# A graph layer's edge loop on one core: lots of four edge tiles gathered once, and the spread of the shift in three bf16 parts

## The chip, the cores and the metric

One core of one Trainium2 chip runs the whole layer in one launch. The metric is the device time of a run in microseconds (us), lower is better. Engines: PE (TensorE: matmuls, with their weight loads listed apart as PEld), DVE (VectorE), ACT (ScalarE), POOL (GpSimd, which also writes the descriptors of every gather), SP (SyncE, which only starts transfers and waits).

## The reference, cut to what matters

```
N = 6250 nodes, D = 256, 8 heads of 32, 100000 edges (src, dst), sorted by dst;
dst = min(6250 * uniform^2, ...)            # low destinations are common, high ones rare
xn = layernorm(x)
h = xn @ W; a_src, a_dst = per-head sums of h * att_src, h * att_dst
e = leaky_relu(a_src[src] + a_dst[dst]); alpha = exp(e - max_dst e) / sum_dst(...)
gnn = segment_sum(alpha * h[src], dst) + bias
mix = linear attention of xn (phi = elu + 1; kv = phi(k)^T v, ksum = sum phi(k); q kv / (q ksum)) @ wo + bo
x1 = x + gnn + mix
out = x1 + mixture of 2 of 8 experts over layernorm(x1), with its own layernorm
```

## The kernel before, in words

Nodes are in 49 blocks of 128 (NT = 49). Four phases follow each other. **Setup**: x is loaded and normalised, xn is turned on PE and multiplied by W; the rows h with a_src (264 numbers, ROW) go to a DRAM table; a_dst and a per-node upper bound of the logit (the shift) stay in SBUF (`aa`). A plan of steps is computed on the chip: the edges, sorted by dst, are cut into tiles of 128 (ET = 784 with padding), and a step is a pair (edge tile, node block). The step goes to the next tile unless the tile ends in a later block; then it goes to the next block with the same tile. That gives 784 + 48 = 832 steps.

**Edge loop**: 52 bodies of 16 steps, written as four quads of four steps each, so 208 quads. For each quad:

- POOL gathers the four tiles' source rows, one indirect DMA of 128 rows each (`gathers`, line 596) into a ring of 16 tiles. It gathers for every step, so a tile that meets two blocks is gathered twice.
- ACT makes the one-hot matrices: edge by node (`one_hot_far`, line 707, and line 717) for summing, node by edge (lines 714 and 720) for spreading; it makes p from the logits (`p_of`), copies four indices for the gathers (`stage`, line 733) and starts the load of the next destinations (`load_dlr`).
- PE spreads a_dst and the shift to the edges (`spread_ad`, line 966: four float32 matmuls of 16 columns) and sums up the weighed rows (`sum_up`, line 976: four float32 matmuls of 264 columns, each into a PSUM bank of its own).
- DVE forms the logits (lines 1333, 1336, 1339), multiplies the gathered rows by p in place (`weigh`, line 1311) and adds each of the four sums to `acc` (line 1321, four adds per quad).

PE's order is `sum_up(q+1)`, `spread_ad(q+3)`, a hook; DVE's is score and adds, a hook, `weigh(q+2)`.

**Hooks**: the linear attention rides in the bodies. Bodies 0 to 25 hold its first half (`kv_h0` lines 985 and 987, `kv_h2` lines 997 and 1002, one pair of node blocks per body; line 1002 sums phi(k) by matmuls of one column, line 1355 adds them), body 25 its turning point (`m_stage`). Bodies 26 to 51 hold its second half (`att_h0` line 1034, `att_h1` 1042, `att_h2` 1051, `att_h3` 1060 and 1062).

**After the loop**: x1, its statistics and the experts; none of this is touched by the change.

```
pool.wait_ge(idx_staged, 4 * i + j // QUAD + 1)          # gathers: the indices are staged
pool.wait_ge(summed, 4 * i + j // QUAD + 1)              # and the ring's tiles are free
...
pe.wait_ge(added[t], q + 4 if t < QUAD - 1 else q + 5)   # sum_up: the bank of tile t is free
```

Of the kernel before, what the change touches and what calls it, by code (L numbers as in the profile page):

```python
# [23 lines left out]
I32 = mybir.dt.int32  # L24
# [29 lines left out]
STEPS = ET + NT - 1  # L54
BODIES = STEPS // BODY
SC = -(-STEPS // P)
SW = SC * P
WHOLE = EDGES // P
NB = NT - 1
CH = 112  # L60
CL = EP // CH
SUMS = (0, 1, 3, 4)
AD_AT = 448
P_AT = AD_AT - QUAD * HEADS
# [13 lines left out]
assert STEPS == BODIES * BODY and NT % 16 == 1 and BODIES >= 2 * PAIRS + 4 and CL % 16 == 0  # L78


def gps_layer(nc, x, src, dst, gW, g_as, g_ad, g_bias, wq, bq, wk, bk, wv, bv, wo, bo, Wr, br, W1, b1, W2, b2,
              gamma, beta, out, table, src_pad, dst_pad, asrc_tab, smax_tab, xn_d, xa_d, dst_rows, spread):
    with ExitStack() as ctx:
# [15 lines left out]
        aav = aa[:].rearrange("p (n k) -> p n k", k=24)  # L99
        ident = sb("ident", [P, P])  # L100
        iota_f = sb("iota_f", [P, P])
        ones = sb("ones", [P, P])
        zeros = sb("zeros", [P, D])
# [13 lines left out]
        brow_aa = sb("brow_aa", [1, SW], I32)  # L117
        brow_acc = sb("brow_acc", [1, SW], I32)
        dl = sb("dl", [P, SW])
        srci = sb("srci", [P, SW], I32)  # L120
        idx = sb("idx", [P, BODY], I32)
# [12 lines left out]
        def area(size, parts=P, ints=False):  # L134
# [8 lines left out]
        before, stepk, moved = area(WHOLE, NB), area(SW, NB), area(SW, NB)  # L143
# [4 lines left out]
        rows_i = area(2 * SW, ints=True).rearrange("p (k c e) -> p k c e", k=2, c=SC)  # L148
        rows_f = area(2 * SW).rearrange("p (k c e) -> p k c e", k=2, c=SC)

# [5 lines left out]
        assert at[0] >= 128 + BODY * ROW + 40 * P + BODY * P // 2 + 5 * QUAD * HEADS  # L156
# [7 lines left out]
        gath = area(BODY * ROW).rearrange("p (t f) -> p t f", f=ROW)  # L164
        at[0] = 16 * HW
        oh = [area(QUAD * P).rearrange("p (t d) -> p t d", t=QUAD) for _ in range(4)]
        oht = [area(QUAD * P).rearrange("p (t e) -> p t e", t=QUAD) for _ in range(2)]
        away = [area(QUAD * P).rearrange("p (t d) -> p t d", t=QUAD) for _ in range(2)]
# [3 lines left out]
        ev = area(QUAD * HEADS).rearrange("p (t k) -> p t k", t=QUAD)  # L172
        kxs = area(2 * D).rearrange("p (c n) -> p c n", c=C)
        ea, ph, qn = area(2 * D), area(2 * D), area(2 * D)
        xg = area(2 * D).rearrange("p (t f) -> p t f", f=D)
# [24 lines left out]
        const, ld, pads, padded, wts, wg_in, att_in = (sem(n) for n in ("const", "ld", "pads", "padded", "weights", "wg_in", "att_in"))  # L200
# [11 lines left out]
        zeroed, ksum_zero, parts_made, gb_in = sem("zeroed"), sem("ksum_zero"), sem("parts_made"), sem("gb_in")  # L212
        idx_staged, oh_made, oht_made, ad_made, eu_made, eu_pos, p_made, den_put, weighed, summed = (
            sem(n) for n in ("idx_staged", "oh_made", "oht_made", "ad_made", "eu_made", "eu_pos", "p_made",
                             "den_put", "weighed", "summed"))
        added = [sem(f"added{t}") for t in range(QUAD)]
        et_made, el_made, away_made, dlr_used, ksum_added, dlb_made, dst_rows_out = (
            sem(n) for n in ("et_made", "el_made", "away_made", "dlr_used", "ksum_added", "dlb_made", "dst_rows_out"))
        dlr_in = [sem(f"dlr_in{j}") for j in range(4)]
        got = [sem(f"gathered{i}") for i in range(BODY)]  # L220
# [30 lines left out]
        def exact_maxima_pool(pool):  # L251
# [3 lines left out]
            pool.wait_ge(gen_pool, 1)  # L255
            pool.dma_start(i_src, src_flat.rearrange("(p j) -> p j", j=CL)).then_inc(gen_dma, 16)
# [108 lines left out]

        def p_bank(j):

            return bank[2 if j % 2 == 0 else 7][:, P_AT:P_AT + QUAD * HEADS].rearrange("p (t k) -> p t k", t=QUAD)

# [6 lines left out]
        def _(sp):  # L376
# [15 lines left out]
            with nc.allow_non_contiguous_dma(reason="the last destination of each edge tile"):  # L392
                sp.dma_start(ld_i, dst[0:WHOLE * P].rearrange("(t e) -> e t", e=P)[P - 1:P, :]).then_inc(ld, 16)
            load_x(3)
            load_x(4)
            for k, (a, b) in enumerate(((src, src_pad), (dst, dst_pad))):
                flat = b.rearrange("t e -> (t e)")
                sp.dma_start(flat[0:EDGES].rearrange("(a b) -> a b", a=32), a.rearrange("(a b) -> a b", a=32)).then_inc(padded, 16)
                if k == 0:
                    sp.wait_ge(pads, 2)  # L400
                sp.dma_start(flat[EDGES:EP].rearrange("(a b) -> a b", a=1), pad_i[:, k, :]).then_inc(padded, 16)
# [8 lines left out]
            with nc.allow_non_contiguous_dma(reason="256 numbers"):  # L410
                sp.dma_start(bqs[:], bq.rearrange("(c p) -> p c", p=P)).then_inc(wts, 16)
            for t, w in ((gam, gamma), (bet, beta)):
                sp.dma_start(t[:], w.rearrange("(a f) -> a f", a=1).broadcast_to([P, D])).then_inc(gb_in, 16)
# [26 lines left out]
            def kv(r, w=2):  # L440
                sp.wait_ge(g_made, r + 1)
                if w == 2:
                    sp.dma_start(xg[:, :, 0:D], rows_of(xn_d, 2 * r, 2)).then_inc(xg_in, 16)
                else:
                    sp.dma_start(xg[:, 0, 0:D], xn_d[(NT - 1) * P:NP, :]).then_inc(xg_in, 16)

            def att(r, w=2):
                sp.wait_ge(xo_made, r + 1)
                if w == 2:
                    sp.dma_start(xr, rows_of(x, 2 * r, 2)).then_inc(xr_in, 16)  # L450
                else:
                    sp.dma_start(xr[0:LAST, 0, :], x[(NT - 1) * P:N, :]).then_inc(xr_in, 16)

            with sp.Fori(0, PAIRS) as r:
                kv(r)
            kv(PAIRS, 1)
            with sp.Fori(0, PAIRS) as r:
                att(r)
            att(PAIRS, 1)
# [31 lines left out]
        def _(pool):  # L491
# [16 lines left out]
            link(pool.memset(ones[:], 1.0))  # L508
            pool.memset(pad_i[:, 0, :], 0).then_inc(pads, 1)
# [14 lines left out]
            link(pool.iota(stepk, [[1, SW]], base=0, channel_multiplier=0, allow_small_or_imprecise_dtypes=True))  # L524
# [24 lines left out]
            def row_gathers(k, t, cs):  # L549
                for c in cs:  # L550
                    pool.indirect_dma_start(out=rows_i[:, 1 - k, c, :], out_offset=None, in_=t[:, :],  # L551
                                            in_offset=bass.IndirectOffsetOnAxis(ap=tcol_i[:, c:c + 1], axis=0)).then_inc(rows_got, 16)
# [7 lines left out]
            keep(1)  # L560
            deviation(5)
# [9 lines left out]
            pool.wait_ge(padded, 64)  # L571
            keep(4)
            row_gathers(0, dst_pad, range(0, 4))
            deviation(7)
            keep(5)
            row_gathers(0, dst_pad, range(4, SC))
            deviation(8)
            keep(6)
            row_gathers(1, src_pad, range(0, 4))
            keep(7)  # L580
            row_gathers(1, src_pad, range(4, SC))
            for g in range(8, QUADS + 1):
                keep(g)
# [5 lines left out]
            def gathers(i, quads=range(4)):  # L589
                for j in [QUAD * k + t for k in quads for t in range(QUAD)]:  # L590
                    if j % QUAD == 0:
                        pool.wait_ge(idx_staged, 4 * i + j // QUAD + 1)
                        if not isinstance(i, int):
                            pool.wait_ge(summed, 4 * i + j // QUAD + 1)
                        settle(pool)                  
                    pool.indirect_dma_start(out=gath[:, j, :], out_offset=None, in_=table[:, :],  # L596
                                            in_offset=bass.IndirectOffsetOnAxis(ap=idx[:, j:j + 1], axis=0)).then_inc(got[j], 16)

            pool.wait_ge(aa_kept, QUADS + 1)
            gathers(0, range(2))  # L600
# [5 lines left out]
            gathers(0, range(2, 4))  # L606

            with pool.Fori(1, BODIES) as i:
                gathers(i)
# [45 lines left out]
        def _(act):  # L655
# [14 lines left out]
            def zero(g):  # L670
                act.wait_ge(xn_stored[g % 3], 16 * (g // 3 + 1))
                if g < 6:
                    act.copy(accx[:, 8 * g:8 * g + 8, :], zeros[:].unsqueeze(1).broadcast_to([P, 8, D])).then_inc(zeroed, 1)
# [18 lines left out]
            act.wait_ge(srci_made, 1)  # L692
            act.copy(idx[:], srci[:, 0:BODY]).then_inc(idx_staged, 4)
            zero(5)
            zero(6)

            def load_dlr(q, j):

                act.wait_ge(dlr_used, q + 1)
# [3 lines left out]
            def one_hot_far(q):  # L703

                act.wait_ge(oh_made, q + 1)
# [4 lines left out]
            def one_hots(q, j, u):  # L710

                act.wait_ge(dlr_in[j % 4], 16 * u + 16)
                act.wait_ge(oht_made, q + 1)
                act.activation(away[0], dlr[:, QUAD * (j % 4):QUAD * (j % 4) + QUAD, :], ACT.Abs, bias=place[:], scale=-1.0).then_inc(dlr_used, 1)  # L714
                act.wait_ge(away_made, q + 1)
                act.wait_ge(summed, q + 1)
                act.activation(oh[j % 4], away[1], ACT.Relu, bias=ones[:, 0:1], scale=-1.0).then_inc(oh_made, 1)  # L717
                act.wait_ge(dlr_used, q + 1 + 4)
                act.wait_ge(ad_made, q + 1)
                act.activation(oht[j % 2], away[0], ACT.Relu, bias=ones[:, 0:1], scale=-1.0).then_inc(oht_made, 1)  # L720
# [881 lines left out]
```

## Time and profile before

| | us |
|---|---|
| median of 3 runs | 1579.24 (1576.74 to 1588.39) |
| the profiled execution | 1574.23 |
| its span | 1572.4 |
| first gather of the edge loop issued | 90.5 |
| last add of the edge loop ended | 1162.5 |
| mean granted clock of PE, share of full speed | 0.904 |

The span is cut at the first gather and the last add: 90.5 us of setup, 1072.0 us of edge loop, 409.9 us of what follows. The granted clock is 1.00 when PE runs at 2.4 GHz throughout, and 0.50 at 1.2 GHz. The profile's busy times of PE contain stretches at either level.

### The profile page before, as it was taken

To read this page: it belongs to the slowest core of one execution; us is meant where nothing else is said; L and a number is where in the kernel's file an instruction comes from. 1 tells how busy PE (TensorE), PEld (TensorE's weight loads), DVE (VectorE), ACT (ScalarE), POOL (GpSimd) and SP (SyncE) were. 2 spreads that over 40 slices of the span, in tenths; PEclk is the share of its full clock that TensorE was granted. 3 is DMA by queue.
4 is the path that set the end of the run, shared out by engine and by line. 5 is a ranking of instruction groups with operands and counts; after the bars stand their busy time and mean duration, and the time that the engine had idled before them with its cause. 6 is when DMAs were issued, how large, how long until landed. Compare 5 with 4: busy or idle time off the path is not lost.

```text
span 1572.4 us, 29242 instructions
## 1 busy us (share of the span) xinstructions
PE 1414.5 (90%) x6481; PEld 1082.3 (69%) x6482; DVE 977.1 (62%) x2574; ACT 998.8 (64%) x2754; POOL 977.8 (62%) x1095
## 2 busy tenths in 40 slices
PE   8868898989889998888999999999967999999998
PEld 6646776777777776677877777777733567566665
DVE  7546766667666766677768677677788424333242
ACT  3677877778777877688778778778737221211211
POOL 4757777777777777677777777777757323323231
PEclk9978999889898988899789789788889999999999
DMA  9845555555555555455555555555510200000000
GB/s 273 292 136 142 150 147 145 146 146 149 147 146 147 149 144 143 110 147 149 141 143 150 135 145 147 141 144 146 141 39 1 71 17 20 20 17 23 13 23 19
DMA packets 118173, 184.93 MB, mean 118 GB/s; under 512 B 23034, under 2 KB 91262, under 8 KB 118110
## 3 DMA queue, kind: packets, MB, share of 16 engines
q0 software_dynamic: 40384, 113.43, 27.7%
q1 hardware_dynamic: 47806, 43.86, 8.9%
q10 hardware_dynamic: 29952, 27.28, 7.5%
q8 instruction: 13, 0.21, 0.1%
q14 instruction: 18, 0.15, 0.0%
HBM read 164.81 MB, written 20.48 MB: 118 GB/s over the span
## 4 chain that ended last, share of the span: by engine, by line
PE 69%; DMA 11%; DVE 10%; issue 5%; POOL 4%; DVEq 1%; ACT 0%; SPq 0%; POOLq 0%
PE bank L976 23%; PE bank L1155 11%; PE bank L1165 11%; DMA work<-table,idx 10%; PE bank L966 8%; PE bank L997 4%; PE bank L1062 4%; DVE acc L1321 3%; PE bank L1034 3%; PE bank L987 2%; POOL work L596 1%; PE bank L1002 1%; DVE work L1458 1%; POOL work L551 1%; DVE acc L1451 1%
## 5 line engine op out<-in xcount | busy, mean ns | idle before, releaser
L596 POOL DMA_INDIRECT work<-table,idx x832 | 786.4, 945 | 279.0 <-issue 267.2
L976 PE MATMUL bank<-work 128*128 128x264 f32 x1664 | 499.5, 448 | 102.7 <-DVE acc L1321 97.3
L976 PEld LDWEIGHTS bank<-work 128*128 128x128 f32 x1664 | 311.4, 209 | 234.7 <-issue 109.8
L1321 DVE TENSOR_TENSOR acc<-acc,bank 128x264 f32 x832 | 356.9, 429 | 42.1 <-PE bank L976 0.9
L707 ACT ACTIVATE work<-iota_f,dl 128x128 f32<-128x128 f32 x832 | 263.4, 389 | 1.1 <-issue 1.1
L966 PEld LDWEIGHTS bank<-aa,work 128*128 128x128 f32 x1664 | 249.4, 215 | 20.9 <-issue 2.1
L1311 DVE TENSOR_TENSOR work<-work,bank 128x1024 f32<-128x1024 f32 x208 | 251.0, 1207 | 2.3 <-ACT bank L727 2.3
L855 ACT ACTIVATE work<-bank,work 128x512 f32<-128x512 f32 (+1 forms) x104 | 68.8, 661 | 268.4 <-PE bank L1155 268.0
L966 PE MATMUL bank<-aa,work 128*128 x1664 | 225.8, 269 | 0.8 <-ACT work L720 0.8
L1333 DVE TENSOR_TENSOR work<-work,bank 128x32 f32<-128x32 f32 x208 | 38.9, 187 | 231.0 <-PE bank L966 136.7
L725 ACT ACTIVATE work<-work 128x32 f32<-128x32 f32 x208 | 47.3, 227 | 212.0 <-DVE work L1339 211.6
L1155 PE MATMUL bank<-xT,work 128*128 (+1 forms) x416 | 172.0, 572 | 0.7 <-DVE work L1528 0.7
L1165 PE MATMUL bank<-work 128*128 128x256 f32 (+1 forms) x784 | 171.9, 378 | 0.0
L1165 PEld LDWEIGHTS bank<-work 128*128 128x128 f32 (+1 forms) x784 | 147.8, 189 | 26.9 <-issue 5.7
L714 ACT ACTIVATE work<-work,place 128x512 f32<-128x512 bf16 x208 | 149.2, 717 | 0.0
L717 ACT ACTIVATE work<-work,ones 128x512 f32<-128x512 f32 x208 | 147.0, 707 | 0.7 <-PEq L951 0.7
L720 ACT ACTIVATE work<-work,ones 128x512 f32<-128x512 f32 x208 | 146.9, 706 | 0.0
L640 POOL TENSOR_TENSOR work<-work,half 128x1 f32<-128x1 f32 x49 | 35.3, 721 | 172.9 <-DVE work L1556 169.2
L1155 PEld LDWEIGHTS bank<-xT,work 128*128 128x128 f32 x416 | 77.2, 192 | 88.4 <-issue 87.7
L1549 DVE TENSOR_TENSOR work<-bank,work 128x256 f32<-128x256 f32 x49 | 20.8, 425 | 163.7 <-PE bank L1165 163.2
L634 POOL TENSOR_TENSOR work<-work 128x256 f32<-128x256 f32 x49 | 35.7, 729 | 78.9 <-DVE work L1541 78.9
L1062 PE MATMUL bank<-m_sb,work 128*128 128x256 f32 x196 | 66.7, 479 | 0.0
(215 smaller groups left out, 1544.9 us busy)
## 6 DMA issues: line engine op xcount, KB each, us to landing
work<-dst_rows ACTq DMA_DIRECT2D x208, 128.0 KB, 3.4
work<-table,idx POOLq DMA_INDIRECT x832, 3.0
table<-work SPq DMA_DIRECT2D x12, 528.0 KB, 5.7
xn_d<-acc SPq DMA_DIRECT2D x6, 1024.0 KB, 7.4
work<-xn_d SPq DMA_DIRECT2D x24, 256.0 KB, 3.3
work<-in_x_dram SPq DMA_DIRECT2D x24, 256.0 KB
out_dram<-work SPq DMA_DIRECT2D x48, 128.0 KB, 1.7
acc<-in_x_dram SPq DMA_DIRECT2D x4, 1024.0 KB, 12.1
```

The costliest lines, as they stand in the source:

```text
L596: pool.indirect_dma_start(out=gath[:, j, :], out_offset=None, in_=table[:, :], in_offset=bass.IndirectOffsetOnAxis(ap=idx[:, j:j + 1], axi ...
L707: last = act.activation(away[1][:, t, :], iota_f[:], ACT.Abs, bias=dl[:, bass.ds(QUAD * q + t, 1)], scale=-1.0)
L714: act.activation(away[0], dlr[:, QUAD * (j % 4):QUAD * (j % 4) + QUAD, :], ACT.Abs, bias=place[:], scale=-1.0).then_inc(dlr_used, 1)
L717: act.activation(oh[j % 4], away[1], ACT.Relu, bias=ones[:, 0:1], scale=-1.0).then_inc(oh_made, 1)
L720: act.activation(oht[j % 2], away[0], ACT.Relu, bias=ones[:, 0:1], scale=-1.0).then_inc(oht_made, 1)
L966: last = pe.matmul(bank[2 if j % 2 == 0 else 7][:, o:o + 16], oht[j % 2][:, t, :], aa[:, 8:][:, bass.ds(b[t], 16)], start=True, stop=True)
L976: last = pe.matmul(bank[SUMS[t]][:, 0:ROW], oh[j % 4][:, t, :], gath[:, 4 * (j % 4) + t, :], start=True, stop=True)
L1062: last = pe.matmul(o, qn[:, m * 2 * P + t * P:m * 2 * P + t * P + P], m_sb[:, m, :], start=False, stop=(m == C - 1))
L1155: last = pe.matmul(bank[k % 4][:, 0:n], w1s[:, e, c, j * P:j * P + P], xTv[:, c, bass.ds(4 * P * g, n)], start=(c == 0), stop=(c == C - 1))
L1165: last = pe.matmul(bank[4 + t][0:min(P, n - t * P), 0:D], hT[:, k, t * P:min(t * P + P, n)], w2s[:, k, :], start=(k == 0), stop=(k == EJ - 1))
L1311: dve.tensor_mul(h, h, p_bank(j).unsqueeze(3).broadcast_to([P, QUAD, HEADS, FH])).then_inc(weighed, 1)
L1321: dve.tensor_add(sums, sums, bank[SUMS[t]][:, 0:ROW]).then_inc(added[t], 1)
```

## The change

- A **lot** is four edge tiles (512 edges). A step is now a pair (lot, block), and all four tiles of the lot meet that block: 196 lots + 48 = 244 steps. The loop has 61 bodies of 4 steps.
- A lot is **gathered once**: 784 gathers. It lies in one of four slots (`SLOTS`) and is read in every step that uses it, so `weigh` writes to a tile of its own (`wgt`, two of them). SP hands lots over: it waits for the last weigh of a lot and tells POOL (`lot_free`), waits for a lot's four gathers and tells DVE (`arrived`), and stages 16 indices with a small DMA. The numbers waited for come from tables on the chip (`lot_in`, `lot_out`).
- `sum_up` accumulates its four matmuls in **one PSUM bank** (two in turn); DVE makes one add per step.
- `spread_ad`: a_dst and the shift are split into three bf16 parts whose sum is exact; each tile takes three bf16 matmuls of 16 columns accumulated in PSUM, 12 per step. The split costs DVE five more operations in the setup.
- The node-by-edge one-hot moves from ACT (two operations of 512) to DVE: one comparison, bf16 in and out (`one_hot_of_dst`).
- The sum of phi(k) comes from a column of ones beside xn: line 1002's matmuls and line 1355's add go; `kv_h2` has 257 columns.
- The starts of the hooks' loads move from SP to ACT (`kv_in`, `att_in_`); `stage` leaves ACT.
- The attention's second half is spread thinner: three bodies of every four have it, and the last three bodies have none.
- Setup: the sources are read straight instead of gathered by POOL (14 gathers of 128 rows become 8), and the turning of the rows leaves the middle of PE's projection loop for its end.

```diff
-STEPS = ET + NT - 1
-BODIES = STEPS // BODY
+NQ = ET // QUAD
+STEPS = NQ + NB
+BODIES = STEPS // 4
+SLOTS = 4
+LOT = QUAD * ROW
-SUMS = (0, 1, 3, 4)
+SUMS = (0, 1)
...
+            def lots(g, h, more=True):
+                last = counts_of(sp, lot_out, 4 * g - 4, 4, STEPS)
+                for j in range(4):
+                    sp.wait_ge(weighed, last[j])
+                    sp.sem_inc(lot_free, 1)
+                    sp.wait_ge(got[(j + 2) % 4], QUAD * 16 * g + (QUAD * 16 if j >= 2 else 0))
+                    sp.sem_inc(arrived, 1)
+                    if j == 1 and more:
+                        stage(g + 1, 1 - h)
...
-                        pool.wait_ge(idx_staged, 4 * i + j // QUAD + 1)
-                            pool.wait_ge(summed, 4 * i + j // QUAD + 1)
+                    pool.wait_ge(idx_in[h], ...)
+                        pool.wait_ge(lot_free, 4 * (g if isinstance(g, int) else g[0]) + j - 3)
...
-                act.activation(away[0], dlr[...], ACT.Abs, bias=place[:], scale=-1.0).then_inc(dlr_used, 1)
-                act.activation(oht[j % 2], away[0], ACT.Relu, bias=ones[:, 0:1], scale=-1.0).then_inc(oht_made, 1)
...
                 for t in range(QUAD):
-                    last = pe.matmul(..., oht[j % 2][:, t, :], aa[:, 8:][:, bass.ds(b[t], 16)], start=True, stop=True)
+                    for k in range(3):
+                        last = pe.matmul(ads_bank(j)[:, t, :], oht[j % 2][:, t, :], parts[:, 16 * k:][:, bass.ds(b, 16)], start=(k == 0), stop=(k == 2))
...
             def sum_up(q, j):
+                if after(q, 2):
+                    pe.wait_ge(added, q - 1)
                 for t in range(QUAD):
-                    pe.wait_ge(added[t], q + 4 if t < QUAD - 1 else q + 5)
-                    last = pe.matmul(bank[SUMS[t]][:, 0:ROW], oh[j % 4][:, t, :], gath[:, 4 * (j % 4) + t, :], start=True, stop=True)
+                    last = pe.matmul(bank[SUMS[j % 2]][:, 0:ROW], oh[j % 4][:, t, :], wgt[j % 2][:, t, :], start=(t == 0), stop=(t == QUAD - 1))
...
+            def one_hot_of_dst(q, j, u):
+                dve.wait_ge(dlr_in[j % 4], 16 * u + 16)
+                if after(q, 2):
+                    dve.wait_ge(ad_made, q - 1)
+                dve.tensor_scalar(oht[j % 2], dlr[:, QUAD * (j % 4):QUAD * (j % 4) + QUAD, :], place[:], None, ALU.is_equal).then_inc(oht_made, 1)
+            def add(q, j, b):
+                dve.wait_ge(summed, q + 1)
+                sums = acc[:, bass.ds(b, ROW)]
+                dve.tensor_add(sums, sums, bank[SUMS[j % 2]][:, 0:ROW]).then_inc(added, 1)
...
+            with pe.Fori(0, PAIRS // 3 - 1) as u:
+                for v in range(3):
+                    body(A + 1 + 4 * u + v, att(3 * u + 1 + v))
+                body(A + 4 + 4 * u, {})
```

## Rows read from the trace of the kernel before

**Rows 1.** Chain of waits, 400 to 445 us: start, length, what.
```profile
399.96 1.82 PE bank L997 x8
401.78 0.79 PE bank L1002 x8
402.57 1.89 PE bank L976 x8
404.45 0.80 PE bank L966 x8
405.25 0.12 PE bank L985
405.37 0.86 PE bank L987 x4
...
429.83 0.95 POOL work L596
430.77 0.30 issue
```

**Rows 2.** Two stretches of the loop: busy time per engine, granted clock, DMA.
```profile
90.00:615.00 525.00, 460.00 (x2264) 368.34 (x2263) 346.70 (x867) 416.78 (x1213) 393.21 (x416) 0.88 0.57 146
650.00:1150.00 500.00, 465.93 (x2309) 385.34 (x2308) 370.27 (x913) 406.37 (x1202) 371.06 (x393) 0.87 0.55 143
```

**Rows 3.** Groups by line: busy, mean ns | idle before, and releaser.
```profile
L596 POOL DMA_INDIRECT work<-table,idx x832 | 786.4, 945 | 279.0 <-issue 267.2 <-ACT idx L733 6.7 <-DMA table<-work 4.5
...
L1321 DVE TENSOR_TENSOR acc<-acc,bank 128x264 f32 x832 | 356.9, 429 | 42.1 <-PE bank L976 0.9
L707 ACT ACTIVATE work<-iota_f,dl 128x128 f32<-128x128 f32 x832 | 263.4, 389 | 1.1 <-issue 1.1
L1311 DVE TENSOR_TENSOR work<-work,bank 128x1024 f32<-128x1024 f32 x208 | 251.0, 1207 | 2.3 <-ACT bank L727 2.3
...
L714 ACT ACTIVATE work<-work,place 128x512 f32<-128x512 bf16 x208 | 149.2, 717 | 0.0
...
L1333 DVE TENSOR_TENSOR work<-work,bank 128x32 f32<-128x32 f32 x208 | 38.9, 187 | 231.0 <-PE bank L966 136.7 <-DMA work<-table,idx 94.2
```

**Rows 4.** Timeline, 799 to 835 us, in the attention's second half.
```profile
804.18 0.63 PE L1051 MATMUL bank<-ident,work 128*128 128x128 f32 x4
...
807.39 3.16 PE L976 MATMUL bank<-work 128*128 128x264 f32 x8 [2.57 <-DVE acc L1321]
...
813.61 3.87 PE L976 MATMUL bank<-work 128*128 128x264 f32 x8
...
817.27 1.73 PE L966 MATMUL bank<-aa,work 128*128 x8
...
824.85 1.97 PE L1034 MATMUL bank<-xT,wqs 128*128 x8
...
833.17 1.06 PE L1042 MATMUL bank<-kb,work 128*128 128x8 f32 x8
```

**Rows 5.** Timeline of the setup, 44 to 95 us.
```profile
58.20 2.76 DVE L1202 TENSOR_SCALAR acc<-acc,work 128x256 f32<-128x256 f32 x8 [2.85 <-POOL work L516]
58.54 1.04 POOL L551 DMA_INDIRECT work<-dst_pad,work  x1 [0.18 <-issue]
...
76.38 1.76 PE L906 MATMUL bank<-ident,work 128*128 128x128 f32 x7 [6.92 <-DVE work L1259]
...
90.46 0.97 POOL L596 DMA_INDIRECT work<-table,idx  x1 [4.51 <-DMA table<-work]
...
92.57 0.57 DVE L1291 TENSOR_TENSOR work<-work,aa 128x392 f32<-128x392 f32 x1 [1.19 <-issue]
```

**Rows 6.** Timeline at the turning point and at the loop's end.
```profile
640.49 0.94 POOL L596 DMA_INDIRECT work<-table,idx  x1 [5.64 <-issue]
...
1150.44 0.95 POOL L596 DMA_INDIRECT work<-table,idx  x1 [0.30 <-issue]
...
1160.39 2.11 DVE L1321 TENSOR_TENSOR acc<-acc,bank 128x264 f32 x4 [0.90 <-PE bank L976]
```

More of the change, by code:

```diff
@@ L438, in _, with stage @@
                 sp.wait_ge(xn_stored[k], 16 * (2 + (k == 0)))
[L440 to L459, printed above, removed]
+            def stage(g, h):
+                sp.dma_start(idx[:, BODY * h:BODY * h + BODY], srci[:, bass.ds(BODY * g, BODY)]).then_inc(idx_in[h], 16)
+            def lots(g, h, more=True):
[7 more added lines that the diff above has]
+                        stage(g + 1, 1 - h)
+            sp.wait_ge(src_padded, 32)
+            sp.wait_ge(srci_made, 1)
+            stage(0, 0)
+            stage(1, 1)
+            for j in range(2):
+                sp.wait_ge(got[j], QUAD * 16)
+                sp.sem_inc(arrived, 1)
+            with sp.Fori(0, NG16 // 2 - 1) as u:
+                lots(2 * u + 1, 1)
+                lots(2 * u + 2, 0)
+            lots(NG16 - 2, 1)
+            lots(NG16 - 1, 0, more=False)
+            for j in range(2, 4):
+                sp.wait_ge(got[j], QUAD * 16 * NG16)
+                sp.sem_inc(arrived, 1)
             picks = []
@@ L605, in _ @@
             pool.sem_inc(sm_ready, 1)
-            gathers(0, range(2, 4))
-            with pool.Fori(1, BODIES) as i:
-                gathers(i)
+            gathers(0, 0, range(2, 4))
+            with pool.Fori(0, NG16 // 2) as u:
+                gathers((2 * u + 1, u), 1)
+                gathers((2 * u + 2, u + 1), 0)
             def add_xa(g):
@@ L760, in att_h1, with body @@
                          rq[:, 0:w * HEADS].unsqueeze(2).broadcast_to([P, w * HEADS, FH])).then_inc(rqx_made, 1)
-            def body(i, early, late, left=2):
+            def body(i, early, late):
                 for j in range(4):
@@ L1303, in _ @@
-            dve.sem_inc(ksum_added, 2)
+            then(dve.scalar_tensor_tensor(out=aav[:, :, 16:24], in0=sm, scalar=SLOPE, in1=sm, op0=ALU.mult, op1=ALU.max))
+            left = aav[:, :, 8:24]
+            for k in range(3):
+                cast = dve.tensor_copy(partv[:, :, 16 * k:16 * k + 16], left)
+                if k < 2:
+                    then(cast)
+                    then(dve.tensor_sub(left, left, partv[:, :, 16 * k:16 * k + 16]))
+            cast.then_inc(shift_ready, 1)
+            dve.wait_ge(zeroed, 7)
@@ L1359, in m_stage @@
                 dve.wait_ge(g_made, PAIRS + 2)
-                dve.wait_ge(ksum_added, PAIRS + 1 + 2)
-                then(dve.tensor_copy(kvg, bank[6][:].rearrange("p (m f) -> p m f", m=C)))
+                for m in range(C):
+                    dve.tensor_copy(ksum[:, m:m + 1], bank[KV[m]][:, D:D + 1])
+                    last = dve.tensor_copy(kvg[:, m, :], bank[KV[m]][:, 0:D])
+                then(last)
                 for m in range(C):
```

495 lines of the change are left out of this document (271 added, 224 removed).

## The prediction

> **What bounds the kernel now.** I cut the span at the loop's first gather (90.5 us) and its last add (1162.5): 1072 us of loop between 90.5 and 409.9 us that the change hardly touches. Inside the loop I read the groups by line first, then the chain, then the timeline, to find who never rests. POOL looks idle a quarter of the time, but look at what ends its pauses: of 279 us before gathers, 267 are "issue", nothing that anybody else owes it, and the one-time wait for the table and ACT's index copy come to 11 [rows 3]. The chain shows the beat: 0.95 us of gather, 0.30 us of issue [rows 1]. So a gather costs POOL 1.25 us, a quad 5.0, and 832 of them 1040 of the 1072 us. POOL is the bound in both halves; the rest is 5.6 us at the turning point [rows 6], little stops, and the 11 us from the last gather to the last add [rows 6].
>
> PE is close behind. At the full clock a quad's `sum_up` takes 1.89 us, `spread_ad` 0.80, and a pair of node blocks adds 0.98 twice for `kv_h0`, 1.82 and 0.79 for `kv_h2` [rows 1], together 15.3 us of a 20.0 us body. In the second half a pair costs 1.97 + 0.63 + 1.06 [rows 4] and two times the 0.98 for `att_h3`, whose matmuls have the shapes of `kv_h0`, so 5.6, and the body 16.4. PE isn't at the full clock, though: its mean is 0.88 and 0.87 of it in the two halves [rows 2]. In the low stretches `sum_up` takes 3.87 us and `spread_ad` 1.73 [rows 4]; such a stretch follows a pause like the 2.57 us ahead of the `sum_up` at 807.39 [rows 4]. DVE is named there, but DVE itself waits for gathered rows, 94.2 us ahead of line 1333 in all [rows 3]. With 16.4 / 0.87 = 18.9 us of a 20 us body, PE has little room left. This is what the sum turns on.
>
> **The lots on POOL.** The number of lots in each stretch comes from the reference's sorted destinations by the kernel's own rule: block 0 has some 28 lots, block 47 two. The first 104 steps (bodies 0 to 25) use 93 lots, the last 140 steps (bodies 26 to 60) 102 or 103. A lot is four gathers, 5.0 us [rows 1]. POOL then needs 93 x 5.0 = 465 us in the first part (520 before) and 515 in the second (520 before). The 48 gathers saved are worth 60 us, nearly all in the first part, where early bodies still take four lots.
>
> **PE per step.** `sum_up` has the same four matmuls, 1.89 us. Its waits for DVE's adds go (four per quad before, now one against two banks that alternate). `spread_ad` becomes 12 bf16 matmuls of 16 columns; the trace has none. From above: 0.80 us for eight float32 pieces, each with a weight load [rows 1], 0.10 each, so 1.2 us. From below: the bf16 matmul of 256 columns takes 0.12 us with its load [rows 1], and 256 columns at 2.4 GHz are 0.107 of it, so hardly 0.02 each, 0.24 in all; it can't be negative, as 12 instructions are still issued. I take the middle, 0.7, which saves 0.1 per step. The Trainium skill (TensorE: Matmul & The Clock Gate, Back-to-back issue gap) puts the floor of a small matmul at 25 ns, or about 62 when the sequencer decodes it, which would make 0.3 to 0.75 us; the sum stays with 0.7.
>
> A step is then 2.6 us of PE. A body of the first part is 4 x 2.59 + 1.96 + 1.82 = 14.1 us (line 1002's 0.79 goes; the 257th column is nothing). Against it POOL has 465 / 26 = 17.9. At a clock of 0.88 PE needs 16.0. The first part stays POOL's.
>
> **The second part.** Here 35 bodies stand where 26 did, 25 of them with a pair. PE at the full clock: 25 x (10.4 + 5.6) = 400. In the ten bodies without a pair DVE is longer than PE's 2.6: three small operations of 0.19, one add 0.43, `weigh` 1.21 [rows 3], the new comparison, and 0.45 of waiting for ACT's p (two small operations, the nearest row is DVE's 0.19), together 2.95, 11.8 per body, 118. The comparison of 512 bf16 isn't in the trace; a small operation is 0.19 and one of 1024 is 1.21 [rows 3], and I take 0.3. Sum 518 us at the full clock, against 515 of POOL. Neither hides in the other completely. Four slots let POOL run three lots, 15 us, ahead, which evens out three bodies with a pair (16 us of PE, about 15 of POOL) and one without (11.8 against 15). What matters is the clock c. With pauses for gathers as now it would be 0.87; with a PE that is always fed, near 1. I take 0.92, between the two: 518 / 0.92 = 563 us. The turning point costs 10 more (5.6 us of POOL stopped there before [rows 6], and PE has DVE's copies to wait for).
>
> **ACT and DVE.** ACT loses the two operations of 0.7 us [rows 3] and the index copy per step. It keeps four of 0.39 [rows 3], one of 0.7 and three small ones: about 2.9 us per step, and 0.6 for hooks, under any step here (4.1 to 4.5). Its new DMA starts go behind that same work; the loads they start are needed a body later, so I cost them at nothing. If that cover went, an issue and its landing would be a few us per pair, on `kv_h2`. DVE loses three adds of 0.43 per step [rows 3] and gains 0.3: 11.8 us per body plus 2.5 of hooks, under 16. The chain from `spread_ad` to `weigh` (logits, p, product) is about 3 us and has a whole step of PE to hide in. Behind DVE's wait for `arrived` stand its comparison and `weigh`; PE waits for both. Where the rows come late that wait is what today's wait for the gathers is; the relay through SP adds between nothing and the 0.30 us that POOL's own issue takes [rows 1], and not to POOL.
>
> **Setup.** PE stood 6.9 us in the middle of its projections for the gathered rows [rows 5]; they are now turned at the end. The table is complete that much earlier, and the first gather waited for nothing else (4.51 us for the table's store [rows 5]). That is worth at most 9 us, the pause and some 2 of turning, and at least nothing, if SP's index DMA eats it; I take 7. The split adds five DVE operations of twice the size of one with 0.57 us [rows 5], 4 to 5 us before the first `spread_ad`, while POOL gathers the first lots. First gather at 83.5 instead of 90.5.
>
> **The sum**, on the profiled execution (span 1572.4, 1.8 around it): 83.5 + 465 + 563 + 10 + 409.9 = 1531.4 us of span, 1533 with what lies around, 41 us less than its 1574.2. The tail of 11 us is in the 563, since the last three bodies run on lots that are already there. The median of the runs was 5 us above the profiled one, so the forecast is 1538. Less than 1% either way, 16 us, is about what a measurement of this kernel can't tell from no change.
>
> **Rivals.** (1) PE is fed and the clock recovers: c = 0.98, 529 us for the second part, 1499 on the profiled execution, 1504 as a median. For it: matmuls fill a larger share of each step. Against it: the early bodies of the second part still need 13 lots in 16 steps, 65 us of POOL for 60 of PE.
>
> (2) The comparison on DVE stops POOL. If each holds POOL up for its own 0.3 us, that is 104 x 0.3 = 31 us in the first part and about half of 140 x 0.3 = 42 in the second, 52 in all: 1590. Eight DVE scalar operations in a row took 2.76 us at 58.20, and the gather that began among them took 1.04 us instead of 0.94 [rows 5], so a hold-up of 0.1 at most: 17 us, 1555. The Trainium skill (SBUF — State Buffer, Who interferes with whom) speaks for the higher price: a scalar operation of DVE from SBUF to SBUF may take the port pair that it shares with GpSimd, and the gather's descriptors are then not written until it ends. The operation of [rows 5] may not have been in that mode, so the trace doesn't refute it.
>
> (3) Slower: PE sets the second part at a low clock. In a low stretch every term of a step is doubled, and with PE as the bound nothing hides that. Break-even: 968.4 + 518 / c = 1572.4, so c = 0.86, hardly under today's 0.87 [rows 2]. At c = 0.80 the second part takes 647, and the kernel 1618, 1623 as a median. For it: the loop now has 244 steps and 140 of them, not 104, in the second half; the low level lasted on in the trace though PE was busy from 807.39 to the `spread_ad` at 817.27 [rows 4].
>
> (4) It doesn't do what it says: the relay over SP (weighed, then got, in turn, in one queue) frees slots late, so that POOL rests between lots. A slot is free 4 us after its rows land, and POOL comes back to it after 15 us; at 0.25 us per lot lost all the same, 49 us, 1587. Nothing in the trace speaks for it.
>
> **Chances.** Forecast 0.5, rival 1 0.2, rival 2 0.12, rival 3 0.1, rival 4 0.08. The range has to hold 8 in 10: from 1498, a little under rival 1 (its floor is POOL's 515 us, 1490), to 1586 (a clock of 0.85 in the second part, or most of rival 2 or 4). Faster by over 1% (under 1563): the forecast down to a clock of 0.88, rival 1 and a share of 2, 0.70; within 1%: 0.17; slower by over 1%: rival 3 and the far end of 4, 0.13.
>
> **What would show it.** In the profile after: gathers still 1.25 us apart almost without stops up to the turning point, which comes 83.5 + 465 = 548 us into the span (the loop's half was at 630); 784 of them; in the second part, POOL stopping for free slots while PE never waits for rows; granted clock above 0.87 there; the group of `spread_ad` near 0.06 us apart per matmul; the comparison near 0.3 us; gathers no longer than 0.95 us beside it. The first gather near 83.5. It would be wrong if the comparison or the gathers beside it are longer, if PE pauses for `weigh` rather than for gathers (then DVE's or ACT's chain is the bound, not the work), or if the low stretches of the clock stay as many.

## The result, and the profile after

| | before | after |
|---|---|---|
| median | 1577.58 us (7 runs) | 1597.01 us (7 runs, 1595.15 to 1600.91) |
| the profiled execution's span | 1572.4 | 1595.2 |
| first gather | 90.5 | 83.35 |
| last add ended | 1162.5 | 1184.6 |
| after the last add | 409.9 | 410.6 |

The ratio is 1.012 [1.010, 1.015]: the kernel is 1.2% slower, where I had forecast 1538 us, 2.6% faster, and a range that ended at 1586. Against the predicted span of 1531.4 the measured one is 63.8 us longer. The setup is right to 0.15 us, what follows the loop to 0.7; the 63 us lie in the loop.

The lines of the setup and of the loop's end, from the timeline of the changed kernel (start, length, what, and the idle time before with its releaser), stand against [rows 5, 6]:

```profile
83.35 1.04 POOL L650 DMA_INDIRECT work<-table,idx  x1 [4.97 <-DMA idx<-srci]
...
88.45 1.22 POOL L650 DMA_INDIRECT work<-table,idx  x1 [0.31 <-issue]
...
89.98 1.31 POOL L650 DMA_INDIRECT work<-table,idx  x1 [0.30 <-issue]
...
1168.33 0.95 POOL L650 DMA_INDIRECT work<-table,idx  x1 [0.30 <-issue]
...
1184.15 0.43 DVE L1428 TENSOR_TENSOR acc<-acc,bank 128x264 f32 x1 [2.51 <-PE bank L1057]
```

Then the groups, against [rows 3]. Look at the fourth: 286 us idle before DVE's add (before, 42), and half of that has "issue" as its releaser, so nobody owed DVE anything.

```profile
L650 POOL DMA_INDIRECT work<-table,idx x784 | 743.8, 949 | 347.1 <-issue 262.8 <-SPq L494 79.4 <-DMA idx<-srci 5.0
L1057 PE MATMUL bank<-work 128*128 128x264 f32 x1952 | 567.9, 441 | 233.8 <-DVE work L1421 227.3 <-issue 4.2 <-DVE acc L1428 2.1
...
L1421 DVE TENSOR_TENSOR work<-work,bank 128x1024 f32<-128x1024 f32 x244 | 297.6, 1220 | 62.9 <-ACT bank L775 61.3
...
L1428 DVE TENSOR_TENSOR acc<-acc,bank 128x264 f32 x244 | 103.9, 426 | 286.5 <-issue 145.6 <-PE bank L1057 140.4
L1405 DVE TENSOR_SCALAR work<-work,place 128x512 bf16<-128x512 bf16 x244 | 88.7, 364 | 0.0
```

Two stretches of 100 us with POOL's busy time and count alone (the granted clock behind it), and under them those of [rows 2]. POOL keeps its beat of 80 gathers per 100 us in the first part, as forecast (368 by 548 us, where I had 372), and is down to 63 in the second.

```profile
300.00:400.00 100.00, 75.62 (x81) 0.87 0.55 151
...
800.00:900.00 100.00, 59.79 (x63) 0.89 0.50 127
...
90.00:615.00 525.00, 408.17 (x2802) 326.31 (x2803) 298.14 (x730) 318.21 (x1006) 389.47 (x411) 0.88 0.55 148
650.00:1150.00 500.00, 391.60 (x2882) 321.65 (x2881) 317.59 (x789) 314.53 (x1013) 313.03 (x331) 0.91 0.50 131
```

So POOL isn't the bound there, and PE (392 of 500 us busy) isn't at work all the time either. The chain of waits shows what holds them up. These are its lines at the head of a body in the second part; the operations of [rows 1] have their counterparts here: `sum_up` L1057, `spread_ad` L1047. "DVEq" is DVE's sequencer, the part of the engine that reads instructions and holds registers.

```profile
859.93 0.88 PE bank L1139 x4
...
861.37 0.35 DVEq L381
861.73 0.10 DVE work L1421
861.86 0.97 DVEq L391
862.93 0.31 DVEq L387
863.28 0.19 DVEq L387
863.65 0.30 DVEq L387
...
865.42 0.19 DVEq L387
866.12 0.18 issue
866.30 0.19 DVE work L1410
...
867.65 1.23 DVE work L1421
868.88 0.23 issue
869.11 3.65 PE bank L1057 x8
872.76 0.29 PE bank L1047 x12
873.05 1.88 PE bank L1057 x8
```

Read it from the top. At 861.37 DVE's sequencer starts to load the numbers of the body's four steps: four blocks (L381, 0.35 us), four slots (L391, 0.97), and then the four lot numbers of `counts_of` (L387), each by a load of its own, 0.31, with a register operation of 0.19 and a bounds check behind it, 0.72 us from one to the next. The last ends at 865.6. Only one `weigh` lies beside all that, from 861.65 to 862.86. The add ahead of the scores starts at 865.96 after 3.10 us without work, PE gets its product at 869.11, and its `sum_up` then takes 3.65 us, not 1.88: it runs at the low level, 1.2 GHz, as the one after a pause does in [rows 4]. That isn't the only time: 47 of the 244 `sum_up` of the changed kernel take over 3 us, and 43 of them are, like this one, the first behind the loads at the head of a body. DVEq is 10% of the whole chain.

Before, the same sequencer had one load of 16 values per body, which ran beside a `weigh` (both start at 103.9 us); it stood nowhere in the chain. All instances of each line, min/median/max in ns, before:

```profile
L362 DVEq TENSOR_LOAD <-brow_acc x52: 1096/1102/1126, 103.9 to 1146.3; - x52
```

and after:

```profile
L387 DVEq FUSED_REGOPS  x397: 57/190/190, 91.9 to 1174.8; - x199
...
L387 DVEq TENSOR_LOAD <-lot_in x244: 297/307/326, 91.6 to 1174.4; - x122
...
L391 DVEq TENSOR_LOAD <-lot_at x62: 524/964/1008, 91.0 to 1172.9; - x62
...
L381 DVEq TENSOR_LOAD <-brow_acc x61: 352/357/367, 101.6 to 1172.5; - x61
```

The Trainium skill (DMA: Bandwidth & Descriptors, Latency and other measured facts) gives such a load a floor of about 600 ns. Here the trace differs for two of the four: 307 ns for one value and 357 for four lie below it; the other load of four, 964, and that of sixteen, 1102, lie above.

### The profile page after: what moved, and what is told of

Its sections match the earlier page's. It is cut to its first block, busy times and chain, and to the rows that moved or that the text cites. A ratio compares the mean times of both kernels' runs of the same rounds, so it can differ in the third digit from the quotient of the medians.

```text
span 1595.2 us, 32952 instructions
## 1 busy us (share of the span) xinstructions
PE 1308.6 (82%) x7840; PEld 996.2 (62%) x7841; DVE 895.2 (56%) x2354; ACT 827.8 (52%) x2419; POOL 929.5 (58%) x1043
## 4 chain that ended last, share of the span: by engine, by line
PE 53%; DVE 13%; issue 11%; DVEq 10%; ACT 4%; POOL 4%; DMA 4%; ACTq 1%; SPq 1%; POOLq 0%
PE bank L1057 19%; PE bank L1239 10%; PE bank L1249 10%; DVEq L387 5%; DVE work L1421 5%; POOL work L650 4%; DMA work<-table,idx 3%; PE bank L1139 3%; DVEq L391 2%; PE bank L1079 2%; PE bank L961 2%; PE bank L1047 2%; PE bank L1068 1%; ACT work L773 1%; ACT work L759 1%
## 5 line engine op out<-in xcount | busy, mean ns | idle before, releaser
L1057 PE MATMUL bank<-work 128*128 128x264 f32 x1952 | 567.9, 441 | 233.8 <-DVE work L1421 227.3
L1057 PEld LDWEIGHTS bank<-work 128*128 128x128 f32 x1952 | 408.1, 216 | 328.7 <-issue 212.3
L759 ACT ACTIVATE work<-iota_f,dl 128x128 f32<-128x128 f32 x976 | 312.0, 392 | 54.3 <-issue 22.8
L1428 DVE TENSOR_TENSOR acc<-acc,bank 128x264 f32 x244 | 103.9, 426 | 286.5 <-issue 145.6
L767 ACT ACTIVATE work<-work,ones 128x512 f32<-128x512 f32 x244 | 172.5, 707 | 0.1
L1047 PEld LDWEIGHTS bank<-parts,work 128*128 128x128 bf16 x2928 | 112.9, 98 | 46.9 <-issue 10.2
L1047 PE MATMUL bank<-parts,work 128*128 x2928 | 111.0, 170 | 0.0
L1405 DVE TENSOR_SCALAR work<-work,place 128x512 bf16<-128x512 bf16 x244 | 88.7, 364 | 0.0
L1079 PE MATMUL bank<-work 128*128 128x257 f32 (+1 forms) x196 | 56.2, 434 | 0.0
L775 ACT ACTIVATE bank<-work 128x32 f32<-128x32 f32 x244 | 49.1, 201 | 7.8
```

Of the source, the lines that this page charges most:

```text
L759: last = act.activation(away[1][:, t, :], iota_f[:], ACT.Abs, bias=dl[:, bass.ds(QUAD * q + t, 1)], scale=-1.0)
L1047: last = pe.matmul(ads_bank(j)[:, t, :], oht[j % 2][:, t, :], parts[:, 16 * k:][:, bass.ds(b, 16)], start=(k == 0), stop=(k == 2))
L1057: last = pe.matmul(bank[SUMS[j % 2]][:, 0:ROW], oh[j % 4][:, t, :], wgt[j % 2][:, t, :], start=(t == 0), stop=(t == QUAD - 1))
L1079: last = pe.matmul(bank[KV[m]][:, 0:D + 1], ph[0:k, t * D + m * P:t * D + m * P + P], xg[0:k, t, :], start=False, stop=(w == 1))
L1405: dve.tensor_scalar(oht[j % 2], dlr[:, QUAD * (j % 4):QUAD * (j % 4) + QUAD, :], place[:], None, ALU.is_equal).then_inc(oht_made, 1)
L1428: dve.tensor_add(sums, sums, bank[SUMS[j % 2]][:, 0:ROW]).then_inc(added, 1)
```

## The experiments

Theory D: DVE's register loads at the head of the body stop DVE, and behind it PE. Rival S: the relay on SP does it (SP loads four numbers of its own in `lots`, and POOL's idle time names `SPq L494`). Theory P: PE at a low clock is the bound. In the following, `counts_multi` loads all the numbers by one instruction without checks, as `lots_of` does, and takes the larger of each and 1. Line numbers of the experiments are up to 20 higher.

**e1: DVE's lot numbers by one load.**

```diff
-  ..., counts_of(dve, lot_in, 4 * i + 2, n, NQ)
+  ..., counts_multi(mybir.EngineType.DVE, lot_in, 4 * i + 2, n, NQ)
```

> DVE reads its four lot counts of a body (lot_in) with one load instruction and a max with 1, in place of four loads with an assertion each. Nothing of the computation changes. Theory D (DVE's own register loads at the head of each body, 4.4 us from 861.3 to 865.7 in the profile after, stand on the path of the second part, while POOL hides them in the first): some 2.5 us less for each of the 35 bodies from body 26 on, up to 87 us, until POOL's 515 us or PE sets that part: 1510 to 1545. Theory S (SP's own loads, which delay the slot that it hands to POOL): no change, 1590 to 1600. Theory P (PE at a low clock is the bound): no change, 1590 to 1600.

Measured 1504.88 us, ratio to before 0.952 [0.946, 0.958]. The one edit takes 92 us away, more than expected (the range began at 1510). `sum_up` takes over 3 us in 25 steps, where it was 47.

**e2: SP's numbers by one load**, DVE's as in the change.

```diff
-  last = counts_of(sp, lot_out, 4 * g - 4, 4, STEPS)
+  last = counts_multi(mybir.EngineType.SP, lot_out, 4 * g - 4, 4, STEPS)
```

> SP reads its four counts (lot_out) with one load in place of four; DVE stays as in the kernel after. Theory D: within 8 us of 1597. Theory S (POOL waited 79 us for SP's word that a slot is free, since SP spends 2.5 us in loads per four lots): 25 groups of lots in the second part at 2 us each, 40 to 50 us less, 1547 to 1557. Theory P: 1597.

Measured 1594.64 us, 1.011 [1.006, 1.015], the changed kernel's time. So SP's loads aren't the cause, and POOL still waits 79 us for SP. These waits are DVE's lateness handed on, since SP waits for `weigh`: in e1, where SP's part is untouched, they are 28 us.

**e4: both edits.**

> Both DVE and SP read their counts with one load each. Theory D: the same as with DVE alone, 1510 to 1545, and if SP's loads begin to matter once DVE is quick, up to 10 us less. Theory S: as with SP alone. Theory P: 1597.

Measured 1504.42 us, 0.951 [0.947, 0.955]: e1's time again.

**e3: DVE's four single loads twice.**

```diff
+  counts_of(dve, lot_in, 4 * i + 2, n, NQ)
```

Nothing uses the second set.

> DVE reads its four lot counts a second time in every body, and leaves the second set unused. Theory D: 2.9 us more for each of 35 bodies, 100 us, and between 0 and 40 us more in the first part, where the slack behind POOL is 2 to 4 us a body: 1695 to 1740. Theory S and theory P: at most 10 us more, 1597 to 1607.

Measured 1771.92 us, 1.120 [1.115, 1.125]: 175 us more than the changed kernel, and above the range expected. 61 bodies at 4 x 0.72 = 2.88 us are 176, but that the sums agree doesn't mean that each body pays its 2.88. Cut at the start of the 104th add, the last one of body 25 (635.4 us here, 579.8 in the changed kernel), the first part pays 56 us, where 26 bodies have 75 of loads, and the second 121, where 35 bodies have 101. So POOL's cover in the first part was nearly used up by the first four. That the second part pays more than its loads goes with the clock: 0.81 there for 0.91, and a `sum_up` of over 3 us in 71 steps for 47.

**e10: the same loads at other places.** The number and kind of DVE's loads are those of the changed kernel, but one stands ahead of each step's add instead of all four at the head.

```diff
+  if there(q + 2):
+      lots_in[j] = counts_of(dve, lot_in, 4 * i + 2 + j, 1, NQ)[0]
   add(q, j, b[j])
```

> Base: the changed kernel (1597 us). DVE's four single loads with bounds check stay, 0.72 us each, but one stands ahead of each step's add, behind the weigh of the step before (1.21 us), instead of all four at the head of the body. Theory D1 (a load's sequencer work runs beside the instruction that the engine is still executing, so only what is longer than that shows: the pile of four at one place was the fault): 1500 to 1530. Rival D2 (a load is paid wherever it stands, since DVE's sequencer reaches it only when the engine is about to run dry): 1580 to 1600.

Measured 1503.16 us, 0.955 [0.951, 0.959]. This is the sharpest run of the study: no load is removed, and 94 us go. DVE's timeline of e10, at the head of a body (first two lines) and one step on:

```profile
869.79 1.21 DVE L1421 TENSOR_TENSOR work<-work,bank 128x1024 f32<-128x1024 f32 x1
872.30 0.43 DVE L1428 TENSOR_TENSOR acc<-acc,bank 128x264 f32 x1 [1.30 <-issue]
...
874.00 1.22 DVE L1421 TENSOR_TENSOR work<-work,bank 128x1024 f32<-128x1024 f32 x1 [0.20 <-ACT bank L775]
875.13 0.42 DVE L1428 TENSOR_TENSOR acc<-acc,bank 128x264 f32 x1
```

At the head the add comes 1.30 us after the `weigh` (three loads are still there, L381, L391 and one L387). At the next step the 0.72 of a load is nowhere: the sequencer does it from 874.0 to 874.7, while the engine is in its `weigh` of 1.22. In the changed kernel the same pair reads:

```profile
861.65 1.21 DVE L1421 TENSOR_TENSOR work<-work,bank 128x1024 f32<-128x1024 f32 x1
865.96 0.43 DVE L1428 TENSOR_TENSOR acc<-acc,bank 128x264 f32 x1 [3.10 <-issue]
```

A load runs beside the instruction in front of it; what is longer than that is idle time. The Trainium skill (Perfetto Trace Analysis, DVE / Act Engine Instruction) describes the ground for it: the sequencer pushes an instruction into a wait queue and is then free to decode the next. The trace agrees: a load of 0.72 us beside a `weigh` of 1.22 leaves no idle time ahead of the add at 875.13.

**e5: all twelve numbers of a body in one load**, from a table laid out for it; DVE writes it in the setup by three small operations.

```diff
-  b = blocks_of(..., brow_acc, ROW, 4 * i, 4)
-  at, lots_in = lots_of(...), counts_of(...)
+  got12 = nc.values_load_multi_w_load_instructions(tab[0:1, bass.ds(12 * i, 12)], ...)[1]
+  b, at, lots_in = got12[0:4], [... for v in got12[4:8]], [smax(v, 1) for v in got12[8:12]]
```

> Base: the changed kernel with DVE's lot numbers in one load (1504.9 us). Here each body of DVE loads its 12 numbers (block, slot and lot number of four steps) by one load from one table, instead of three loads of four. The three took 0.35 + 0.96 + 0.96 us on DVE's sequencer at the head of each body; one load of 16 took 1.10 in the kernel before. Theory D (what is left of the loads still stands on the path wherever POOL doesn't set the pace): some 1.2 us less for each of the 20 to 35 bodies that DVE and PE set, 24 to 42 us: 1463 to 1481. Rival (POOL and PE have taken over, the loads hide now): 1495 to 1512. Setup gets three small DVE operations, 1 us.

Measured 1496.24 us, 0.949 [0.944, 0.954]. That is inside the rival's range, and the interval overlaps e1's: hardly anything was left to gain, though one load of 0.85 us stands where three had stood. POOL has taken over in the second part as well: from 800 to 900 us it starts 80 gathers, where it was 63 in the changed kernel. The waits over the loop (engine, line, waited for: us in all, times, longest) agree. DVE now waits for lots, 141 us, and POOL hardly for a slot:

```profile
POOL work L659 <- issue: 226.4, 742, 0.5
PE bank L1066 <- DVE work L1434: 151.1, 105, 6.0
DVE work L1423 <- SPq L505: 140.9, 77, 3.3
...
POOL work L659 <- SPq L503: 23.9, 41, 3.9
```

**e9 and e11: a quarter of POOL's work taken away**, on the base of e5 and of the changed kernel. Both leave out one gather of four; the counts that SP waits for are lowered to match.

```diff
-  for t in range(QUAD):
+  for t in range(QUAD if g == 0 else QUAD - 1):
```

> Base: the kernel with DVE's twelve numbers in one load (1496.2 us). After the first four lots POOL gathers three of the four tiles of each lot; the fourth keeps the rows of an earlier lot, so a quarter of the source rows are not those of the reference. Each other instruction stays. POOL then has 3.75 us per lot, not 5.0. Theory P (with the loads out of the way POOL's gathers set the first part and nearly all of the second): the first part falls to PE's and DVE's own time, 26 x 13.9 = 361 us against 465, the second to 475 / 0.95 = 500 against some 520: 1375 to 1400. Rival (the chain from DVE to PE and back sets both parts, POOL only looks busy): 1470 or more.

> Base: the changed kernel (1597 us), with the same edit of POOL: three gathers of four per lot after the first four lots, a quarter of the source rows not those of the reference. Theory D (the changed kernel is set by DVE's loads and what hangs on them; a body of the first part takes DVE 13.9 + 2.9 + 1.3 = 18.1 us with them, POOL 17.9): nearly nothing to gain, 1575 to 1597. Rival (the prediction's picture, POOL sets the first part): 26 bodies go from 17.9 to 14 or 15, 80 to 100 us less, 1500 to 1520.

e9 measured 1373.39 us, 0.874 [0.870, 0.878], and e11 1576.51, 1.001 [0.999, 1.003]. The same edit is worth 123 us once the loads are out of the way, and 20.5 with them. e9 lies just under its range, e11 inside. Most of both falls in the first part: the 104th add starts at 461.5 us in e9 (571.3 in e5) and at 561.4 in e11 (579.8 in the changed kernel). From there to the last add e11 takes 605 us, as the changed kernel does, so POOL's work sets nothing in the changed kernel's second part; e9 takes 499 where e5 takes 517, so even there the limit of PE and DVE lies only 18 us below POOL's. What each does from 200 to 400 us, in the order PE, PEld, DVE, ACT, POOL, clock; e9:

```profile
200.00:300.00 100.00, 92.19 (x719) 75.94 (x718) 76.35 (x187) 81.73 (x259) 75.17 (x80) 1.00 0.64 164
300.00:400.00 100.00, 94.66 (x750) 77.81 (x750) 78.09 (x190) 84.52 (x267) 75.80 (x80) 1.00 0.67 170
```

and e11:

```profile
200.00:300.00 100.00, 81.22 (x563) 64.90 (x562) 56.80 (x138) 61.47 (x195) 59.00 (x63) 0.90 0.50 131
300.00:400.00 100.00, 83.06 (x567) 66.86 (x568) 59.86 (x145) 64.78 (x205) 56.75 (x60) 0.88 0.48 123
```

In e9 POOL still gathers without a stop from 200 to 400 us, so the loop follows it, and PE, busy 92 to 95% of the time, is granted the full clock. In e11 POOL rests and PE stays at 0.9. In the first part of the changed kernel, then, the two limits lie close together: the chain through DVE with its loads is only 18 us in 500 shorter than POOL's gathers.

**e7: four such loads per body in the kernel before**, unused.

```diff
   b = blocks_of(mybir.EngineType.DVE, brow_acc, ROW, BODY * i, BODY)
+  for t in range(4):
+      dve.value_load(brow_acc[0:1, bass.ds(BODY * i + t, 1)], min_val=0, max_val=NB * ROW)
```

> The kernel before, with four single loads with bounds check at the head of each of DVE's 52 bodies, unused: the same form of load that the changed kernel has there. By the changed kernel's profile they take 0.72 us each, 2.9 per body. Theory D (such loads cost what they take only where DVE has no slack in its body; before, POOL set the pace with 20.0 us per body and DVE was busy some 15): at most 1600, no more than 1.5% over 1579. Rival (a load on DVE's sequencer is paid in every body whatever bounds it): 52 x 2.9 = 150 us, 1730.

Measured 1614.64 us, 1.023 [1.019, 1.028]. Both sides missed: 36 us are paid, of 52 x 2.9 = 150. In the second half POOL keeps its beat (74.7 us busy of 100, against 371 of 500 in [rows 2]), in the first it falls from 75 to 70. There the chain of e7 runs through the loads, and again PE's next `sum_up` is at the low clock:

```profile
409.88 1.14 DVE work L1311
411.05 0.32 DVEq L1403
411.40 0.19 DVEq L1403
...
413.21 0.30 DVEq L1403
413.55 0.19 DVEq L1403
...
414.39 0.44 DVE acc L1321
...
414.88 3.45 PE bank L976 x8
```

So three quarters of the loads' time were hidden in the slack that DVE had while POOL set the pace. The first four loads of the changed kernel used most of that slack up, as e3 shows.

**e8: the comparison twice**, on the base of e1, the second time into a spare tile.

```diff
+  dve.tensor_scalar(spare[j % 2], dlr[...], place[:], None, ALU.is_equal)
   dve.tensor_scalar(oht[j % 2], dlr[...], place[:], None, ALU.is_equal).then_inc(oht_made, 1)
```

> Base: the changed kernel with DVE's lot numbers in one load (1504.9 us). Here DVE makes the comparison of 512 bf16 twice per step, the second time into a spare tile that nothing reads; 0.36 us each. Rival 2 of the prediction (the comparison holds up POOL's gathers by its own time): 93 lots of the first part take 0.36 x 104 = 37 us longer, the gathers' mean rises above 0.95 us, and the kernel takes 1540 or more, with the first add of the second part late by 37. Theory D (DVE's own time counts, POOL isn't touched): gathers stay at 0.945 to 0.955 us and keep 80 per 100 us up to 550; only where DVE is in the chain is the 0.36 paid, at most 140 x 0.36 = 50 us: 1510 to 1545.

Measured 1519.20 us, 0.963 [0.958, 0.968], 14 us over e1. Its gathers:

```profile
L658 POOL DMA_INDIRECT work<-table,idx x784 | 745.7, 951 | 274.2 <-issue 233.5 <-SPq L502 35.8 <-DMA idx<-srci 5.0
```

951 ns with two comparisons per step, 949 with one, 945 with none [rows 3]: POOL isn't held up. The Trainium skill (SBUF — State Buffer, Who interferes with whom) says that a `tensor_scalar` in a 2-port mode locks the port pair that DVE shares with GpSimd. No row shows in which mode the comparison ran; in the loop the gathers don't bear such a wait out. Two gathers of the setup were long, those at 88.45 (1.22 us) and 89.98 (1.31), beside DVE's split of the table.

**e6: the spread twice**, on the base of e1, the second time into unused columns.

```diff
+  pe.matmul(bank[...][:, 256 + 16 * t:272 + 16 * t], oht[j % 2][:, t, :], parts[...], ...)
   last = pe.matmul(ads_bank(j)[:, t, :], oht[j % 2][:, t, :], parts[...], ...)
```

> Base: the changed kernel with DVE's lot numbers in one load (1504.9 us). Here spread_ad does its 12 bf16 matmuls twice per step, the second time into unused columns of the same bank; nothing reads them. They took 0.29 us per step in the changed kernel's profile. If PE's own work sets the second part (140 steps) and nothing else: 140 x 0.29 / 0.95 = 43 us, 1548. If the chain from spread to weigh to sum sets it, the same 0.29 is in that chain too, so this alone doesn't tell PE from the chain, but if neither does (POOL and DVE set it): under 1512. If a matmul of the spread really cost 0.06 us, as the 0.7 us per step of the prediction has it: 140 x 0.7 = 98 us, 1600.

Measured 1513.18 us, 0.958 [0.953, 0.963], 8 us over e1, and the intervals overlap. That is a hair above the 1512 that was to mean that neither PE nor the chain sets the pace, and far from 1548. In its chain each of the two blocks of twelve takes 0.29 to 0.30 us:

```profile
701.88 0.29 PE bank L1054 x12
702.17 0.30 PE bank L1057 x12
```

Three tenths of a microsecond of PE per step more cost 8 us, not 43: with e1's edit PE's work doesn't set the second part either, or only in few of its steps.

## Why the prediction was wrong

**The step that failed** is the one on ACT and DVE: "DVE loses three adds of 0.43 per step [rows 3] and gains 0.3: 11.8 us per body plus 2.5 of hooks, under 16". It counted the operations that the engine executes and none that its sequencer executes. The four `counts_of` loads and the split of one load into three were in the change, and were costed at nothing without being named, so their cover wasn't named either. A body's loads take 4.4 us, of which 1.2 lie beside a `weigh` and 3.1 are idle time of DVE ahead of its add. e1 and e10 give back 92 and 94 us, more than the whole miss of 63.

**Why it costs more than the loads.** The 104th add starts at 579.8 us in the changed kernel and at 569.6 in e1: 10 us in the first part, where POOL covers most. From there to the last add it is 605 against 521 us, 84 us in 35 bodies, 2.4 per body, where e1 saves only 2.88 - 0.96 = 1.92 of loads. The rest goes with the clock, as far as the traces tell: the loop's mean is 0.89 and 0.93, PE's busy time in it 858 and 828 us, and a `sum_up` of over 3 us comes 47 and 25 times. The pause that a pile of loads makes can double the next `sum_up`, 3.65 us for 1.88. Which part of the 84 us is pause and which is clock I can't split more closely, since a longer `sum_up` is also waited for.

**The first gather** was right, 83.35 against 83.5. The table's last store starts at 79.26 us for 86.81 before, 7.5 us earlier. It is no longer what the gather waits for last; that is SP's index DMA (4.97 us, `idx<-srci` above), which the prediction had said might eat into the gain. It ate some 0.4 us.

**The first part** was right for POOL, 80 gathers per 100 us. That "the first part stays POOL's" was right by a margin of nearly nothing, as e11 (20.5 us) and e3 (56 of 75 us paid there) show. Of the 63 us too many, 21 lie ahead of the 104th add, which starts at 579.8 us where the sum had the second part begin at 558.5 (83.5 + 465 + 10), and 42 behind it; in e1 it is 11 ahead, and the second part is 42 shorter than forecast.

**The second part** was to take 563 us from the turning point. 518 us of PE and DVE stood against 515 of POOL, and none of the three, as summed up, was the bound. The clock I took, 0.92, was nearly met (0.91), but the stretch wasn't PE's. The sum has a slip besides: it divides DVE's 118 us by PE's clock too. 400 / 0.92 + 118 is 553, not 563, rival 3's break-even is then at a clock of 0.82, and its price at 0.80 is 1588 on the profiled execution.

**The spread** took 0.29 us per step, near the lower bound of 0.24 and not the middle of 0.7; of the floor and the decode-bound figure of the Trainium skill (TensorE: Matmul & The Clock Gate, Back-to-back issue gap) the trace agrees with the first, 0.29 / 12 = 0.024 us. The row of the bf16 matmul with 256 columns, from which I had the lower bound, was the nearest in kind, and I should have gone by it. With 0.4 us less per step PE needs some 40 us less in the 25 bodies with a pair, and then the second part is POOL's: 83.4 + 465 + 10 + 515 and a tail of 11 give a last add at 1084 us; e1 has it at 1090.6.

**The comparison** took 0.364 us for 0.3. It didn't stop POOL in the loop, and rival 2 was nothing.

**ACT's new DMA starts**, costed at nothing, stand for 1% of the chain of the changed kernel (ACTq). No run took them back, so what they cost isn't shown.

**The rivals.** Rival 3, the slower side, had the right sign, and a PE that loses its clock, but the wrong cause: it has PE as the bound, and PE was waiting for DVE for 227 us in `sum_up` alone. Rival 4, a relay that gives slots late, looks like the truth in the groups (`SPq L494`, 79 us) and falls by two runs: e2 takes away SP's loads and leaves the 79 us, and e1 leaves the relay alone and has 28. Of what I had said would show a wrong prediction, three things came: PE pauses for `weigh`, not for gathers; the comparison is longer, though by 0.06 us; and the low stretches stay as many (53 of 244 `sum_up` run at a mean clock under 0.75, 41 of 208 before). Rival 1's 1504 us is e1's time, by coincidence: its mechanism, a PE that recovers its clock, is only half met at 0.95 in e1's second part.

## What to carry to other kernels

Put what an engine's sequencer must do (register loads, checks, register arithmetic) into the sum beside what the engine executes, with its place: it is free beside a long instruction and up to its length (0.72 us beside 1.22 in e10), and it is idle time where it is piled up at the head of a loop. Load many numbers by one instruction, or put single loads behind the longest operations of the body; either was worth 6% here and turned a change that lost 1.2% into one that gains 5%. When an engine's idle time is put down to "issue" and no partner, look at its queue's lines in the chain before anything else, and follow "waits for SP" one step further to what SP waits for.

## What the runs showed of the hardware that I had not expected

- A register load's time doesn't grow in step with its count: 0.31 us for one value, 0.36 (L381) or 0.96 (L391) for four, 0.85 for twelve (e5), 1.10 for sixteen. A single load with its check comes every 0.72 us. L381 and L391 load four values by the same call; why they differ by 0.6 us was not tried.
- A pause of DVE is paid twice where PE waits for it: 3.1 us of loads, and then a `sum_up` of 3.65 us instead of 1.88.
- Twelve bf16 matmuls of 16 columns, each with its own weight load, take 0.29 us.
- With POOL's gathers cut by a quarter (e9) PE ran at a granted clock of 1.00 (2.4 GHz) from 200 to 400 us, busy 92 to 95% of that time; in the changed kernel it was busy 83% and had 0.87 from 300 to 400.
